# Row maxima sent from ScalarE, piece loads with the dimension outermost, values projected four tiles at a time

## The chip, the cores and the metric

The program runs on the eight cores of one Trainium2 chip. Cores 0 to 3 (one die) work on the first sequence of the batch, cores 4 to 7 (the other die) on the second. Every core computes the whole of layer 0 for its sequence of 1024 tokens and its own quarter of the last layer's output. The cores do not talk to each other. The metric is the device time of the slowest core, in microseconds (us), as the median of several executions.

The engines of one core are named as in the profile: PE (TensorE matmuls), PEld (its weight loads), DVE (VectorE), ACT (ScalarE), POOL (GpSimd) and SP (SyncE, which only issues DMA transfers here).

## The reference

Two layers, each an attention block whose result is gated by a feed-forward block: `x = x + s * silu(g)`. What the change touches is the attention of layer 0, which exists twice, once for `s` and once inside `g`:

```
xn = layernorm(x)                                   # x: 2 x 1024 x 128
# s: relative attention, 16 heads of dimension 8, not causal
scores = (Q K^T + Q . rel_k[clip(j - i, -32, 32)]) / sqrt(8)
s = (softmax(scores) (V + rel_v[clip(j - i, -32, 32)])) Wo + b_o
# g: causal attention, 16 heads of dimension 8, on layernorm(xn) * g + b
att = softmax(where(causal, q k^T / sqrt(8), -inf));  y = (att v) Wp + bp
h = xn + y;  g = h + mixture_of_experts(layernorm(h))
```

Layer 1 (linear attention and adapters) comes behind it and is not touched.

## The kernel before, in words

`stage_attention` holds all of the work here, from the start of the program to about 425 us. It goes through 32 heads: causal heads 0 to 9, then the 16 relative heads 10 to 25, then causal heads 26 to 31. Queries and keys stand as three bfloat16 pieces each, in 96 rows of the tiles `q` and `ks` (six combinations of pieces, 8 rows each); three more rows of `q` hold the negated row maxima, so that the second scoring already yields score minus maximum. Each tile has four slots (`RING`), one for each of four heads in turn.

Every head is scored twice:

- The first scoring (`score_piece`, L1053, tiles `h_a_ps`) gives DVE the scores in pieces of up to 512 columns. DVE finds the row maxima (`find_max`, L882 and L902), joins them (`negate_max`), PE transposes them (`turn_max`, L1065), DVE copies the transposed maxima to `h_neg_maxT` (`keep_turned`, L935), and a DMA carries them into the three rows of `q`: `maxima(n)`, issued by SP, L541.
- The second scoring (`score_keys`, L1080 and L1082, for causal heads, `score_pair` for relative ones, tiles `h_b_ps`) goes to ACT, which takes the exponentials (L855) into `h_probs`; PE weighs the values with them (`weigh_values`, L1148). A head's second scoring waits for its maxima (`pe.wait_ge(max_in[...])`).

The first scoring runs two to three heads ahead. Tables written out in the code fix which pieces stand beside which row `j` of which head (`EARLY`, `share`, `MAX_AT`, `LATE_MAX_AT`, `EARLY_MAX_AT`); `max_at` is the row of head n beside which the maxima of head n + 1 are turned: row 2 for causal heads, row 4 for relative ones, rows 4, 4 and 3 for heads 0 to 2.

SP issues in program order. For each head n it waits until head n - 1 has weighed its values, loads the pieces of head n + 3 (`load_head`, L255 and L257: six transfers for a causal head, nine for a relative one), stores a window, then waits for the maxima of head n + 1 and sends them, and then stores cut pieces (L551), tables (L596), and loads table rows (`load_rel`, L285) or gathered windows (`load_by_rel`, L319). The source of a piece load is described with the copy (3, 2 or 1 of them) outermost, then the 8 rows of the head, then 1024 columns.

Ahead of head 0 stands a start phase. Projections are kept by ACT (`keep_job`); the split pieces of head 0 are loaded straight from SBUF (`load_first_head`, L268, twelve transfers of 8 rows), and the pieces of all causal heads go to DRAM (L574) and come back for head 1 and later. Then PE works through eight tiles of 128 tokens. For each tile `project_tile` makes four relative tables (L1172, kept by ACT at L810) and the values of both attentions (L1182, L1183 into `h_o_ps`, kept by ACT at L816, one tile at a time). Two tiles come first, then one after every three pieces of the first scoring of heads 0 and 1 (`TABLES_FIRST`, `PIECES_PER_TABLE`; 12 pieces of head 0, then 8 of head 1, with the maxima of head 0 turned after the 15th piece). The second scoring of head 0 begins at 46.86 us.

Of the kernel before, what the change touches and what calls it, by code (L numbers as in the profile page):

```python
# [126 lines left out]
def is_relative(n):  # L127

    return FIRST_R <= n < FIRST_R + H
# [111 lines left out]

def load_head(sp, G, M, n, parts=range(PIECES)):

    u, relative = n % RING, is_relative(n)
    q_array, k_arrays = (0, (1, 2)) if relative else (3, (4,))
    piece_size = P * S

    def rows(array, piece, step, count):
        return bass.AP(M.split.tensor, (array * PIECES + piece) * piece_size + head_of(n) * (DK * S),
                       [[step, count], [S, DK], [1, S]])  # L250

    for piece in parts:

        r, reps = (0, 3 * DK, 5 * DK)[piece], PIECES - piece
        sp.dma_start(G.q[r:r + reps * DK, u, :], rows(q_array, 0, piece_size, reps)).then_inc(G.loaded[u], 16)  # L255
        for i, array in enumerate(k_arrays):
            sp.dma_start(G.ks[r:r + reps * DK, u, i, :], rows(array, piece, 0, reps)).then_inc(G.loaded[u], 16)  # L257


def load_first_head(sp, G, pieces, a):  # L260

    for piece in range(PIECES):

        r = (0, 3 * DK, 5 * DK)[piece]
        for i in range(PIECES - piece):
            rows = slice(r + i * DK, r + (i + 1) * DK)
            out, source = (G.ks[rows, 0, 0, :], piece) if a else (G.q[rows, 0, :], i)
            sp.dma_start(out, pieces[0:DK, a, source, :]).then_inc(G.loaded[0], 16)  # L268


def loads_of(n):

    return PIECES * (3 if is_relative(n) else 2) if n else PIECES * (PIECES + 1)


def loads_until(n):

    return sum(16 * loads_of(m) for m in range(n % RING, n + 1, RING))

# [54 lines left out]
def stage_attention(nc, G, M):  # L334
# [22 lines left out]

    TABLES_FIRST = 2
    PIECES_PER_TABLE = 3

# [7 lines left out]
    def halves(n):  # L368

        return [(i, hf, hf * BANK, min((hf + 1) * BANK, S if is_relative(n) else (i + 1) * P))  # L370
                for i in range(NS) for hf in range(2) if is_relative(n) or hf * BANK < (i + 1) * P]

    def share(n):

        return [2] * NS if is_relative(n) else [2, 2, 2, 1, 1, 1, 2, 1]
# [8 lines left out]
    for n in range(HEADS):  # L384
        if n < len(EARLY):
            counts, max_at = EARLY[n], EARLY_MAX_AT[n]
        else:
            counts = share(n + 2) if n + 2 < HEADS else [0] * NS
            max_at = MAX_AT if not is_relative(n) else LATE_MAX_AT
        for j in range(NS):  # L390
            row, to_come = to_come[0:counts[j]], to_come[counts[j]:]
            if j == SUMS_AT and n >= 1:
                row.append(("sums", n - 1, 0))
            if j == max_at and n + 1 < HEADS:
                row.append(("max", n + 1, 0))
            beside[n, j] = row
            a_order += row
        if n + 1 >= len(EARLY):
            assert not to_come or to_come[0] == ("piece", n + 3, 0)
# [9 lines left out]
    with ExitStack() as ctx:  # L409
# [3 lines left out]
        def sem(name):  # L413
            return ctx.enter_context(nc.semaphore(f"h_{name}"))
# [24 lines left out]
        for name, shape in (("stats", (NT, 6)), ("mean_var", (NT, 2)), ("var", (2, NT)), ("std", (2, NT)),  # L439
# [46 lines left out]
        proj_kept = sem("proj_kept")  # L486
        v_projected = sem("v_projected")
        v_kept = sem("v_kept")
        max_in = [sem(f"max_in{i}") for i in range(RING)]
# [31 lines left out]

        jobs = [("proj", n // NCH, n % NCH) for n in range(len(plan) * NCH)] + [
            ("rel", t, g) for t in range(NT) for g in range(STRIPS)]
        PROJ_JOBS, SPLIT_JOBS = len(plan) * NCH, 2 * NCH

        def kept(n):

            if n < SPLIT_JOBS:
                return rest_made, n + 1
            return proj_kept, sum(len(plan[job[1]][2]) if job[0] == "proj" else 1 for job in jobs[SPLIT_JOBS:n + 1])  # L530

        def half_of(n):

            return jobs[n][1], slice(jobs[n][2] * BANK, (jobs[n][2] + 1) * BANK)

        @block.sync
        def _(sp):
            def maxima(n):

                sp.wait_ge(a_used, turn_of["max", n, 0] + 1)  # L540
                sp.dma_start(q[AROWS:SROWS, n % RING, :], neg_maxT[:, n % 2, :]).then_inc(max_in[n % RING], 16)  # L541

            def store_window(i):
# [33 lines left out]
            load_head(sp, G, M, 2)  # L577
            maxima(0)
            for n in range(HEADS):
# [7 lines left out]
                if is_relative(n - 1):  # L587
                    store_window(head_of(n - 1))
                if n + 1 < HEADS:
                    maxima(n + 1)  # L590
                if n in (1, 3, 5):
                    store_pieces(n // 2)
                for t in range(2 * n, min(2 * n + 2, NT)):

                    sp.wait_ge(*kept(PROJ_JOBS + (t + 1) * STRIPS - 1))
                    sp.dma_start(bass.AP(M.rel.tensor, t * P * RROW + RPAD, [[RROW, P], [1, H * NREL]]),  # L596
                                 G.rel_sb[:, t, :, :].rearrange("p h r -> p (h r)")).then_inc(G.rel_stored, 16)
# [19 lines left out]
        def _(pool):  # L617
            cut_link = chained(pool, cut_chain)

            def prepare(n):  # L620
# [5 lines left out]
                if n == FIRST_R:  # L626
                    pool.wait_ge(slots_ready, 2)
                for slots in (vs, vs_before, vs_beyond) if is_relative(n) else (vs,):
                    nc.gpsimd.tensor_tensor(slots[:, n % RING, :, 0:DK], values[:, head_of(n), :, :],  # L629
                                            bias.unsqueeze(1).to_broadcast([P, NS, DK]), ALU.add  # L630
                                            ).then_inc(values_ready, 1)
# [73 lines left out]
            for u in range(RING):  # L705
# [3 lines left out]
                                        channel_multiplier=1).then_inc(slot_ready, 1)  # L709

            for t in range(NT):

                pool.wait_ge(*kept(PROJ_JOBS + (t + 1) * STRIPS - 1))
                nc.gpsimd.tensor_copy(G.rel_last[:, :, t], G.rel_sb[:, t, :, NREL - 1]).then_inc(slot_ready, 1)

            pool.wait_ge(v_kept, NT)
            for n in range(3):
                prepare(n)
            for n in range(HEADS):
# [25 lines left out]
        def _(act):  # L745
# [15 lines left out]
            def keep_sums(n):  # L761
                act.wait_ge(pv_done, n * NS + NS)
                nc.scalar.copy(sumT[:, :, :], o_ps[:, :, :]).then_inc(sum_kept, 1)

            def place_far():

# [33 lines left out]
            def keep_job(n):  # L800
# [3 lines left out]
                act.wait_ge(projected, n + 1)  # L804
                if kind == "proj":
                    for out, bias, scale in plan[a][2]:
                        nc.scalar.activation(out[:, c * BANK:(c + 1) * BANK], ps[:, :], ACT.Identity, bias=bias,
                                             scale=scale).then_inc(proj_kept, 1)
                else:
                    nc.scalar.copy(G.rel_sb[:, a, c * RHEADS:(c + 1) * RHEADS, :], ps[:, 0:RW].rearrange(  # L810
                        "p (h r) -> p h r", r=NREL)).then_inc(proj_kept, 1)

            def keep_values(t):

                act.wait_ge(v_projected, t + 1)
                nc.scalar.copy(G.v_both[:, :, t, :], o_ps[:, :, :].rearrange("p i (h d) -> p (i h) d", d=DK)  # L816
                               ).then_inc(v_kept, 1)

# [17 lines left out]
            second_piece(1)  # L836
            first_piece(3)
            second_piece(2)
            keep_normalized(0)
            second_piece(3)  # L840
            keep_normalized(1)
            for n in range(SPLIT_JOBS, PROJ_JOBS):
                keep_job(n)
            for t in range(NT):
                for g in range(STRIPS):
                    keep_job(PROJ_JOBS + t * STRIPS + g)
                keep_values(t)
            for n in range(HEADS):
                for j in range(NS):
# [8 lines left out]
                    if j == 0 and n >= 1:  # L858
                        keep_sums(n - 1)
                    if (n, j) == (FIRST_R + H, NS - 1):  # L860
                        place_far()
# [171 lines left out]
        def _(pe):  # L1033
# [126 lines left out]
            def job(n):  # L1160
# [4 lines left out]
                ps = job_ps[n % len(job_ps)]  # L1165
                if kind == "proj":
                    name, src, _outs = plan[a]
# [7 lines left out]
            def project_tile(t):  # L1175

                for g in range(STRIPS):
                    job(PROJ_JOBS + t * STRIPS + g)
                if t >= 1:

                    pe.wait_ge(v_kept, t)
                nc.tensor.matmul(o_ps[:, 0, :], xnT[:, t * P:(t + 1) * P], G.mat("r_v"), start=True, stop=True)  # L1182
                nc.tensor.matmul(o_ps[:, 1, :], h1T[:, t * P:(t + 1) * P], G.mat("c_v"), start=True, stop=True  # L1183
                                 ).then_inc(v_projected, 1)

# [42 lines left out]
            pe.wait_ge(*kept(len(jobs) - 1))  # L1228
            pe.wait_ge(v_kept, NT)
            pe.wait_ge(ones_in, 16)  # L1230
# [1280 lines left out]
def recurrent_block_kernel(nc, out, **ins):  # L2511
# [11 lines left out]
    with ExitStack() as ctx:  # L2523
# [31 lines left out]
        views, at = {}, 0  # L2555
        both = sum(H * NS * width for width in (VCOLS, DK))
        G.v_both = spare[:, both:both + 2 * H * NS * DK].rearrange("p (h t d) -> p h t d", h=2 * H, t=NS)
        for name, width in (("att", VCOLS), ("yc", DK), ("v_rel", DK), ("v_causal", DK)):
# [112 lines left out]
```

## Time and profile before

| | us |
|---|---|
| median of the three runs | 650.28 |
| lowest and highest run | 640.23 and 681.18 |
| the profiled execution's own time | 641.12 |
| its span on the slowest core (core 2) | 639.4 |
| spans of all cores | 627.8 to 639.4 |

Busy on core 2: PE 589.0 us (92% of the span), DVE 492.1 (77%), ACT 432.7 (68%), POOL 253.2 (40%).

In a row of the timeline the first number is when a group of instructions started, the second how long it took (SPq: how long the queue of SP was at it), then engine, source line, operation, what was written from what was read, and in brackets how long the engine had been idle and who released it. In a row of windows each engine has its busy time in the stretch and its number of instructions; behind them stand the granted TensorE clock (1.00 is 2.4 GHz, 0.50 is 1.2 GHz), the mean busy share of the 16 DMA engines, and GB/s.

### The profile page before, as it was taken

Reading aid. Unit: us, or ns where it says so; the run is one execution under the profiler, and the core shown is the slowest. Engines: PE = TensorE matmul, PEld = TensorE weight load, DVE = VectorE, ACT = ScalarE, POOL = GpSimd, SP = SyncE. Lnnn points to the kernel's source line nnn. Section 1 sums busy time; section 2 is a strip of 40 time slices with the busy share of each in tenths; the row PEclk is TensorE's granted clock in tenths of the full one; section 3 lists DMA queues with packets and bytes.
Section 4 is the critical chain, followed back from the end, with each engine's and each line's share of the span. In section 5 each row is a group of like instructions: output and inputs, shape, how many; then the busy total and the mean of one; then the engine's idle time right before and its main releaser. Section 6 shows DMA issues by size and latency. Waiting matters only on the chain. (4 is left out here: it accounts for less than half of the span.)

```text
span 639.4 us, 14711 instructions; the slowest of 8 cores (627.8 to 639.4 us)
## 1 busy us (share of the span) xinstructions
PE 589.0 (92%) x5522; PEld 365.3 (57%) x5522; DVE 492.1 (77%) x1508; ACT 432.7 (68%) x732; POOL 253.2 (40%) x259
## 2 busy tenths in 40 slices
PE   5889999899999999999999998988998999889996
PEld 2455555444555555555555554556776777468794
DVE  6368887698888887888887577658689999877663
ACT  4756555346777777777777875646978788566623
POOL 4115459820565566766650002243119634110000
PEclk9879999799999999999999999889999999989999
DMA  4212574200334434443332325651092311000000
GB/s 139 87 62 84 207 233 143 62 28 20 119 120 133 152 130 151 143 124 118 120 122 69 114 68 125 123 123 34 3 305 97 109 56 34 1 2 1 1 2 10
DMA packets 65926, 60.26 MB, mean 94 GB/s; under 512 B 19976, under 2 KB 55583, under 8 KB 65727
## 3 DMA queue, kind: packets, MB, share of 16 engines
q1 hardware_dynamic: 65855, 59.32, 30.8%
q8 instruction: 44, 0.72, 0.5%
q14 instruction: 27, 0.22, 0.1%
HBM read 37.40 MB, written 21.46 MB: 92 GB/s over the span
## 5 line engine op out<-in xcount | busy, mean ns | idle before, releaser
L855 ACT ACTIVATE h_probs<-h_b_ps 128x1024 f32<-128x1024 f32 (+7 forms) x256 | 210.9, 838 | 116.1 <-PE h_b_ps L1082 63.7
L902 DVE TENSOR_REDUCE h_part_max<-h_a_ps 128x1 f32<-128x512 f32 (+4 forms) x320 | 151.3, 499 | 15.6 <-PE h_a_ps L1053 15.6
L1053 PE MATMUL h_a_ps<-ks,q 96*128 96x512 bf16 (+3 forms) x544 | 145.5, 331 | 9.5 <-DVE h_part_max L902 7.3
L882 DVE TENSOR_REDUCE h_part_max<-h_a_ps 128x1 f32<-128x512 f32 (+1 forms) x192 | 101.0, 553 | 44.1 <-PE h_a_ps L1056 25.0
L1148 PE MATMUL h_o_ps<-h_probs,vs 128*32 128x256 f32 (+7 forms) x1280 | 113.2, 314 | 0.3
L1053 PEld LDWEIGHTS h_a_ps<-ks,q 96*128 96x128 bf16 x544 | 49.7, 99 | 61.5 <-DVE h_part_max L902 28.6
L1091 PE MATMUL h_b_ps<-q,ks 99*128 99x128 bf16 (+2 forms) x448 | 80.0, 289 | 0.0
L896 DVE CUSTOM_DVE_ANT_0 h_near<-h_a_ps,rel_rows 128x160 f32<-128x160 f32 (+2 forms) x160 | 48.5, 303 | 23.1 <-PE h_a_ps L1053 23.1
L1080 PE MATMUL h_b_ps<-q,ks 99*128 99x512 bf16 (+1 forms) x192 | 54.4, 342 | 8.4 <-DMA q<-h_neg_maxT 7.5
L1642 DVE TENSOR_TENSOR e_mid_pair<-e_mid,e_mid_pair 128x512 fp32r<-128x512 f32 x64 | 55.6, 913 | 6.0 <-ACT e_mid_pair L1527 5.4
L1091 PEld LDWEIGHTS h_b_ps<-q,ks 99*128 99x128 bf16 x448 | 37.1, 100 | 38.3 <-issue 25.9
L1148 PEld LDWEIGHTS h_o_ps<-h_probs,vs 128*32 128x32 f32 x1280 | 46.8, 111 | 21.1 <-ACT h_probs L855 7.9
L758 ACT ACTIVATE h_win<-h_near,h_neg_terms 128x192 f32<-128x192 f32 (+1 forms) x128 | 56.5, 442 | 0.0
L629 POOL TENSOR_TENSOR vs<-results,rows 128x64 f32<-128x64 f32 x32 | 10.1, 320 | 108.2 <-PE h_o_ps L1148 107.9
L1524 ACT ACTIVATE e_mid<-e_bank,cols 128x512 f32<-128x512 f32 x64 | 43.8, 684 | 12.2 <-PE e_bank L1823 8.9
L1842 PE MATMUL e_bank<-e_mid_pair,e_w_pair 128*128 128x512 f32 x192 | 48.1, 399 | 3.8 <-POOL e_w_pair L1451 2.1
L1148 PE MATMUL h_o_ps<-h_probs,x 128*32 128x256 f32 x384 | 51.5, 382 | 0.0
L1148 PE MATMUL h_o_ps<-h_probs,mixer 128*32 128x256 f32 x384 | 51.3, 383 | 0.0
L1823 PE MATMUL e_bank<-e_h2T_pair,e_w_pair 128*128 128x512 f32 x192 | 47.2, 393 | 0.2 <-ACT e_mid L1524 0.2
L1842 PEld LDWEIGHTS e_bank<-e_mid_pair,e_w_pair 128*128 128x128 f32 x192 | 35.4, 188 | 14.7 <-DVE e_mid_pair L1642 3.2
L1527 ACT CAST e_mid_pair<-e_mid 128x512 fp32r<-128x512 f32 x64 | 39.8, 621 | 2.1
L1823 PEld LDWEIGHTS e_bank<-e_h2T_pair,e_w_pair 128*128 128x128 f32 x192 | 35.7, 188 | 9.0 <-issue 0.8
(349 smaller groups left out, 1063.0 us busy)
## 6 DMA issues: line engine op xcount, KB each, us to landing
rel_rows<-rel SPq DMA_DIRECT2D x16, 768.0 KB, 5.4
window<-h_win SPq DMA_DIRECT2D x16, 768.0 KB, 5.7
rel<-by_distance SPq DMA_DIRECT2D x8, 520.0 KB, 5.4
e_w<-in_exp_w SPq DMA_DIRECT2D x16, 256.0 KB, 4.0
by_distance<-gates SPq DMA_DIRECT2D x8, 512.0 KB, 4.2
by_distance<-window SPq DMA_DIRECT2D x8, 504.0 KB, 5.7
by_distance<-in_mats SPq DMA_DIRECT2D x1, 2647.5 KB, 14.1
split<-h_win SPq DMA_DIRECT2D x3, 768.0 KB, 4.4
```

The source lines that it names most:

```text
L758: nc.scalar.activation(win_sb[head % 2][:, i, w0:w1], near[:, head % NEAR_RING, i, w0:w1], ACT.Exp, bias=neg_terms[:, n % NEAR_RING, i, 0: ...
L855: nc.scalar.activation(probs[:, j, lo:S], b_ps[j % 2][:, lo:S], ACT.Exp).then_inc(exp_done, 1)
L882: last = nc.vector.tensor_reduce(parts[:, hf:hf + 1], ps[:, 0:hi - lo], AX.X, ALU.max)
L896: last = nc.vector.tensor_tensor_reduce(near[:, head % NEAR_RING, i, w:w + end - first], ps[:, first - lo:end - lo], rel[:, n % RING, i, w ...
L902: last = nc.vector.tensor_reduce(parts[:, part:part + 1], ps[:, a - lo:b - lo], AX.X, ALU.max)
L1053: last = nc.tensor.matmul(ps[:, a - lo:b - lo], lhs, ks[0:AROWS, u, kind, a:b], start=(m == 0), stop=False, skip_group_check=True)
L1080: nc.tensor.matmul(ps[:, a:b], ks[0:SROWS, u, 0, j * P:(j + 1) * P], q[0:SROWS, u, a:b], start=True, stop=False, skip_group_check=True)
L1091: last = nc.tensor.matmul(b_ps[j % 2][:, a:b], ks[0:SROWS, u, kind, j * P:(j + 1) * P], q[0:SROWS, u, a:b], start=not own, stop=False, ski ...
L1148: last = nc.tensor.matmul(out, slots[:, n % RING, j, :], weights, start=(j == 0), stop=(j == NS - 1), skip_group_check=True)
L1642: nc.vector.tensor_tensor(mid_pair[:, unit % 2, 1, k, :], mid[:, k, :], mid_pair[:, unit % 2, 0, k, :].bitcast(F32), ALU.subtract).then_in ...
L1823: last = nc.tensor.matmul(bank[k][:, :], w1_pair[:, e % 2, i, k * P:(k + 1) * P], h2T_pair[:, j, c * BANK:(c + 1) * BANK], start=(m == 0), ...
L1842: last = nc.tensor.matmul(bank[4 + unit % 4][:, :], w2_pair[:, e % 2, i, k * D:(k + 1) * D], mid_pair[:, unit % 2, j, k, :], start=(k == 0 ...
```

## The change

Three things are changed, and one that follows from them:

1. **Maxima.** `maxima(n)` leaves SP. ACT sends them (`send_maxima`): those of head 0 after the start phase's last copy, those of head n + 1 behind the exponential of row `max_at(n) + 1` of head n.
2. **Piece loads.** `load_head` describes its source with the 8 rows of a head outermost and the copies inside; the rows of `q` and `ks` stand in the new order on both sides of the product. `load_first_head` makes the same layout with three transfers in place of six for each of the two tiles.
3. **Start phase.** The values are projected four tiles to one PSUM bank, as jobs of the same ring of four banks as the tables (`VALUES_AFTER`: behind tables 0 and 1 the causal values, behind tables 5 and 6 the relative ones), and ACT copies 128x512 at a time. One table comes first, then one after every two pieces. The separate hand-over through `h_o_ps` is gone. ACT keeps the first half of `xnT` one step earlier.
4. POOL prepares the values of heads 0 to 2 ahead of its eight small copies of the tables' last column.

The core of the diff:

```diff
 def load_head(sp, G, M, n):
...
-                       [[step, count], [S, DK], [1, S]])
+                       [[S, DK], [step, count], [1, S]])
...
 def load_first_head(sp, G, pieces, a):
     for piece in range(PIECES):
-        r = (0, 3 * DK, 5 * DK)[piece]
-        for i in range(PIECES - piece):
-            rows = slice(r + i * DK, r + (i + 1) * DK)
-            out, source = (G.ks[rows, 0, 0, :], piece) if a else (G.q[rows, 0, :], i)
-            sp.dma_start(out, pieces[0:DK, a, source, :]).then_inc(G.loaded[0], 16)
+        reps = PIECES - piece
+        if a:
+            out, source = G.ks[piece_rows(piece), 0, 0, :], pieces[0:DK, a, piece, :].unsqueeze(1).to_broadcast(
+                [DK, reps, S])
+        else:
+            out, source = G.q[piece_rows(piece), 0, :], pieces[0:DK, a, 0:reps, :]
+        sp.dma_start(out, source).then_inc(G.loaded[0], 16)
...
-    TABLES_FIRST = 2
-    PIECES_PER_TABLE = 3
+    TABLES_FIRST = 1
+    PIECES_PER_TABLE = 2
+    VALUES_AFTER = {0: ("c_v", 0), 1: ("c_v", 1), 5: ("r_v", 0), 6: ("r_v", 1)}
...
         @block.sync
-                if n + 1 < HEADS:
-                    maxima(n + 1)
...
         @block.scalar
+            def send_maxima(n):
+                act.wait_ge(a_used, turn_of["max", n, 0] + 1)
+                act.dma_start(q[AROWS:SROWS, n % RING, :], neg_maxT[:, n % 2, :]).then_inc(max_in[n % RING], 16)
...
+            send_maxima(0)
             for n in range(HEADS):
                 for j in range(NS):
...
+                    if j == max_at(n) + 1 and n + 1 < HEADS:
+                        send_maxima(n + 1)
```

The program order on PE at the beginning of the start phase, before (L1172 are the tables of one tile, L1182 and L1183 its values, L1053 with L1056 a piece of the first scoring):

```order
L1172 MATMUL h_b_ps<-h_near,rel_rows 128x260 x4
L1182 MATMUL h_o_ps<-mats,h_probs 128x128
L1183 MATMUL h_o_ps<-mats,h_probs 128x128
L1172 MATMUL h_b_ps<-h_near,rel_rows 128x260 x4
L1182 MATMUL h_o_ps<-mats,h_probs 128x128
L1183 MATMUL h_o_ps<-mats,h_probs 128x128
L1053 MATMUL h_a_ps<-ks,q 128x128
```

And the same place of the changed kernel, where L1192 are the tables, L1183 is the values and L1065 with L1068 a piece:

```order
L1192 MATMUL h_b_ps<-h_near,rel_rows 128x260 x4
L1183 MATMUL h_b_ps<-mats,h_probs 128x128 x4
L1065 MATMUL h_a_ps<-ks,q 128x128
L1068 MATMUL h_a_ps<-mask_ij,identb 128x128
L1065 MATMUL h_a_ps<-ks,q 128x256
L1068 MATMUL h_a_ps<-mask_ij,identb 128x128
L1192 MATMUL h_b_ps<-h_near,rel_rows 128x260 x4
L1183 MATMUL h_b_ps<-mats,h_probs 128x128 x4
```

The first piece moved ahead by one table, and the values of four tiles stand together behind a table. The numbers of the matmuls for values do not change: sixteen in all.

The queue of SP at the beginning of the main loop, before (L255 and L257 load pieces of heads 2 and 3, L541 sends maxima, L596 stores tables):

```order
L255 DMA q<-split 8x1024
L257 DMA ks<-split 8x1024
L541 DMA q<-h_neg_maxT 3x8x128 [waits h_a_used]
L255 DMA q<-split 24x1x1024
L257 DMA ks<-split 24x1x1024
L255 DMA q<-split 16x1x1024
L257 DMA ks<-split 16x1x1024
L255 DMA q<-split 8x1024
L257 DMA ks<-split 8x1024
L541 DMA q<-h_neg_maxT 3x8x128 [waits h_a_used]
L596 DMA rel<-by_distance 128x1040 [waits h_proj_kept] x2
```

In the changed kernel the sends have left this queue, and ACT has them. The queue of ACT in head 5 (L865 are the exponentials, L777 is the send of head 6's maxima):

```order
L865 ACTIVATE h_probs<-h_b_ps 128x1024
L772 COPY h_sumT<-h_o_ps 128x256
L865 ACTIVATE h_probs<-h_b_ps 128x896
L865 ACTIVATE h_probs<-h_b_ps 128x768
L865 ACTIVATE h_probs<-h_b_ps 128x640
L777 DMA q<-h_neg_maxT 3x8x128
L865 ACTIVATE h_probs<-h_b_ps 128x512
```

What moved is the transfer alone; the exponentials keep their order, and so does every instruction of DVE.

## Rows read from the trace of the kernel before

**Rows 1.** Cores: span and mean granted clock.
```profile
core 1: 627.8 us, clock 0.992
core 2: 639.4 us, clock 0.978
```

**Rows 2.** Windows, core 2: busy PE, PEld, DVE, ACT, POOL; clock, DMA share, GB/s.
```profile
26.00:40.00 14.00, 11.56 (x92) 7.08 (x91) 6.87 (x18) 10.44 (x33) 1.28 (x6) 1.00 0.40 135
40.00:48.00 8.00, 8.00 (x43) 4.66 (x44) 3.81 (x9) 3.09 (x10) 1.62 (x7) 0.58 0.15 43
90.00:130.00 40.00, 35.57 (x407) 18.89 (x403) 29.80 (x96) 19.84 (x34) 34.42 (x33) 0.91 0.43 123
130.00:385.00 255.00, 245.35 (x2755) 132.76 (x2747) 208.11 (x816) 191.38 (x305) 114.84 (x108) 1.00 0.35 108
```

**Rows 3.** Waits of PE over the span: total us, times, longest.
```profile
PE h_b_ps L1080 <- DMA q<-h_neg_maxT: 7.5, 6, 2.9
PE h_a_ps L1053 <- DVE h_part_max L902: 7.3, 31, 0.5
```

**Rows 4.** Timeline of PE, start phase and first row of head 0.
```profile
36.66 0.72 PE L1172 MATMUL h_b_ps<-h_near,rel_rows 32*128 32x260 f32 x8
...
40.00 0.23 PE L1053 MATMUL h_a_ps<-ks,q 96*128 96x128 bf16 x1 [1.98 <-DMA ks<-split]
...
43.91 1.25 PE L1172 MATMUL h_b_ps<-h_near,rel_rows 32*128 32x260 f32 x8
...
46.86 0.63 PE L1080 MATMUL h_b_ps<-q,ks 99*128 99x512 bf16 x1
```

**Rows 5.** Timeline of ACT, start phase.
```profile
19.81 0.59 ACT L785 COPY h_probs<-h_a_ps 128x512 f32<-128x512 f32 x1
...
27.32 1.29 ACT L810 COPY by_distance<-h_b_ps 128x260 f32<-128x260 f32 x4
...
35.30 1.21 ACT L810 COPY by_distance<-h_b_ps 128x260 f32<-128x260 f32 x4 [0.41 <-PE h_b_ps L1172]
...
46.35 0.37 ACT L816 COPY results<-h_o_ps 128x256 f32<-128x256 f32 x1
```

**Rows 6.** Timeline of SP's queue, start phase.
```profile
19.65 4.09 SPq L268 DMA_DIRECT2D q<-h_probs  x6
...
27.86 0.97 SPq L574 DMA_DIRECT2D split<-h_probs  x2
...
33.85 0.76 SPq L255 DMA_DIRECT2D q<-split  x1
...
37.20 0.29 SPq L257 DMA_DIRECT2D ks<-split  x1
```

**Rows 7.** Timeline of PE, first rows of heads 1, 6, 8 and 29.
```profile
55.89 0.60 PE L1080 MATMUL h_b_ps<-q,ks 99*128 99x512 bf16 x2 [0.68 <-DMA q<-h_neg_maxT]
...
100.58 0.60 PE L1080 MATMUL h_b_ps<-q,ks 99*128 99x512 bf16 x2 [1.50 <-DMA q<-h_neg_maxT]
...
120.25 1.03 PE L1080 MATMUL h_b_ps<-q,ks 99*128 99x512 bf16 x2 [2.93 <-DMA q<-h_neg_maxT]
...
399.17 0.60 PE L1080 MATMUL h_b_ps<-q,ks 99*128 99x512 bf16 x2 [1.76 <-DMA q<-h_neg_maxT]
```

**Rows 8.** Timeline of SP's queue: the maxima of heads 1 and 8 are sent.
```profile
53.93 0.74 SPq L541 DMA_DIRECT2D q<-h_neg_maxT  x1
...
115.45 0.75 SPq L541 DMA_DIRECT2D q<-h_neg_maxT  x1
```

**Rows 9.** Windows, core 2, as rows 2: before and after the wait of head 8.
```profile
118.00:119.00 1.00, 0.00 (x0) 0.00 (x0) 0.50 (x3) 0.00 (x0) 0.92 (x2) 1.00 0.13 50
122.00:126.00 4.00, 4.00 (x32) 1.92 (x28) 3.29 (x14) 2.33 (x4) 3.43 (x6) 0.50 0.09 27
```

**Rows 10.** Timeline of ACT in a relative head: its first rows after idle time.
```profile
186.65 1.02 ACT L855 ACTIVATE h_probs<-h_b_ps 128x1024 f32<-128x1024 f32 x1 [1.09 <-PE h_b_ps L1109]
...
189.87 1.02 ACT L855 ACTIVATE h_probs<-h_b_ps 128x1024 f32<-128x1024 f32 x1 [0.41 <-PE h_b_ps L1109]
```

## What was predicted, blind

> **What bounds the kernel now.** I read the cores first: the slowest, core 2, has the lowest clock and is 11.6 us behind the fastest [rows 1], though both do the same work. So part of the time is made of waits that differ from core to core and of a lower clock. Then the windows of core 2: from 130 to 385 us, the relative heads, PE is busy 245.35 of 255.00 us at full clock, DVE 208.11, ACT 191.38 [rows 2]. PE sets the pace there, and the change removes none of its work; this stretch stays. Time can come only from where PE waits or runs slowly. The waits name two causes: 7.5 us in 6 waits for the maxima's DMA, and 7.3 us in 31 short ones for DVE [rows 3]. The second belongs to the order of pieces, which isn't changed. Besides, the start phase has PE idle for 1.98 us until the pieces of head 1 land, and begins head 0 only at 46.86 [rows 4]. Two stretches show a lowered clock: 0.58 from 40 to 48, and 0.91 from 90 to 130 [rows 2], of which 122 to 126 stands at 0.50, the lower of the two levels, 1.2 GHz, right behind the longest wait [rows 7, 9].
>
> **Start phase.** Now: ACT copies one tile's tables in 1.21 us, its last copy of values ends at 46.35 + 0.37 = 46.72, and PE begins head 0 at 46.86 [rows 4, 5]. PE went at full clock until the 1.98 us wait; behind it a tile's table matmuls take 1.25 us in place of 0.72 [rows 4].
>
> New: the first loads are six transfers, not twelve. Six take 4.09 us of SP's queue, 0.68 each [rows 6], so q takes 2.0 us and ks as much: the stores of the split begin at 19.65 + 4.1 = 23.75 in place of 27.86. The distance from there to the first load of head 1 is 33.85 - 27.86 = 5.99, to the last issue of its six another 37.20 + 0.29 - 33.85 = 3.64, and to PE's release 40.00 - 37.49 = 2.5 [rows 4, 6]: head 1 is there at 23.75 + 5.99 + 3.64 + 2.5 = 35.9. ACT has 8 x 1.21 us of tables and 4 copies of values of 128x512, for which the nearest row is a copy of the same shape, 0.59 [rows 5]: 27.32 + 9.7 + 2.4 = 39.4 if it never waits. Seven tables stand ahead of head 1's first piece, so with 2 us for each later step this piece comes at about 36.5, and the load is hidden with 0.6 us to spare. What is late next is the maximum of head 0. DVE's work of the phase is 6.87 + 3.81 = 10.7 us [rows 2], less than ACT's; its last pieces of head 0 end at about 37.5, chain, transpose and copy bring it to 38.9, and ACT, done at 39.4, sends. From issue to PE's release a send took 55.89 - 53.93 = 1.96 us [rows 7, 8]. So head 0 starts at 41.4 at best. I add 0.8 for PE and DVE handing pieces to each other in between, and take 42.2: 4.7 us earlier. Bounds: 5.5 if nothing is lost; nothing, if the clock falls in the phase, since at 1.25 us a table, about as much for values and pieces twice as slow, PE needs over 2 us a tile. Besides, the first 1.2 us of head 0 ran at half clock: 0.6 us. Against it I put 1.5 us, half of what a lowered clock over 6 us would cost (3.0), as PE is busy for only some three quarters of the new phase. Sum: **-3.8**.
>
> **Maxima off SP's queue, loads over more DMA engines.** Head 8's maxima were issued at 115.45, right behind nine loads of a relative head in the same queue, and released PE 4.8 us later, at 120.25, where head 1's send took 1.96 [rows 7, 8]. In between the DMA engines were busy for a share of 0.13, which is two of sixteen, at 50 GB/s [rows 9]: few engines draining a backlog of piece loads, and the send behind them. The Trainium skill (DMA: Bandwidth & Descriptors, Why a DMA increments its semaphore by 16 and not by 1) says that such a transfer runs on as many engines as divide the slowest dimension of both sides, so 3 or 2 before and 8 now; the trace agrees with its 0.13.
> After the change a send leaves at once and meets a third of the backlog. I expect the waits of heads 6, 8 and 29 to go: 1.50 + 2.93 + 1.76 = 6.2 us [rows 7]. The 0.68 us of head 1 stays: its send did not stand behind loads. Sum: **-6.2**, bounds 0 and, with all of rows 3 but head 1's part, -6.8.
>
> **Clock behind these waits.** 0.91 over 40 us is 7.2 us at half rate, 3.6 us lost; 122 to 126 is the middle of it [rows 2, 9]. With the wait of 2.93 gone I take back 2.9 of it, and 1.1 behind head 29's. Sum: **-4.0**, bounds 0 and -5.
>
> **What ACT pays.** 31 sends in the main loop. SP's queue is at one for 0.75 us [rows 8]; ACT's price has no row. Lower bound nothing (the queue issues while an exponential runs), upper bound 0.75 each. In relative heads ACT waits 1.09 us ahead of row 6 and 0.41 ahead of the next head [rows 10], so up to 1.5 us a head is hidden there; in causal heads it has more idle time. The nearest row is SP's: 0.75, nearly all covered. **+0.5**, bounds 0 and 5.
>
> **Rest.** The last gathers no longer wait for sends, and the last head's closing work is released some 0.4 us earlier: **-0.4**. Nothing behind the attention is touched. `keep_normalized` one step earlier and POOL's order move nothing that is waited for: ACT's split copies end together as before, and POOL's values are needed only once head 0 is weighed.
>
> **Sum.** -3.8 - 6.2 - 4.0 + 0.5 - 0.4 = -13.9 us. The profiled execution took 641.1 (span 639.4), which gives 627.2, and I say 627.0. The median shown, 650.3, lies 9 us above that execution, within a spread of 640.2 to 681.2 that the trace does not explain; my sum is made against 641.1.
>
> **Rivals.**
> A. The start phase gives nothing. For it: ACT, PE and DVE now hand over more tightly, PE idles in between, and a lowered clock (1.25 for 0.72) makes PE the bound at over 2 us a tile. Against it: PE held full clock from 26 to 40 [rows 2]. Time: 641.1 - 13.9 + 3.8 = 631.0.
> B. The sends stay late. SP, no longer held by them, now issues bulk stores and table loads right ahead of the sends of heads 5 to 7 and 29, on the same engines. Against it: the long wait of head 8 fell where the engines were nearly idle. The waits and their clock stay: 641.1 - 13.9 + 10.2 = 637.4. The Trainium skill (DMA: Bandwidth & Descriptors, Issuing engines are not separate DMA queues) speaks for it: issuing from another engine saves only issue time.
> C. Both together, the change does nothing: 641.
> D. Slower. ACT is stopped by each send: it also waits there until DVE has copied the maxima, and exponentials behind it wait. With 1.5 us covered a head, it decides only from above 1.5 us a send; at 2.5 us it is 31 x 1.0 = 31 us, 658. Against it: SP's 0.75.
> E. More than forecast, all waits and clock losses gone on every core: 621.
>
> **How the numbers follow.** Forecast (623 to 631) 0.58, A 0.18, B 0.13, C 0.04, D 0.05, E 0.02. The range takes in the forecast, A, B and E and leaves C, D and little else out: 618 to 640. About 2% is what a measurement of this kernel can tell from no change; 2% under 641.1 is 628.3, and 2% under the median is 637.3. Faster: 0.50 of the forecast, E, and a small part of A should the comparison lie nearer the median: 0.56. Same: the rest of the forecast and of A, B and C: 0.39. Slower: D, 0.05.
>
> **What would show it.** Right: head 0's second scoring (L1092) starts near 42; the piece of head 1 does not wait for its DMA; waits of PE for `q<-h_neg_maxT` sum to about 1.3 us; 90 to 130 us has clock 1.00; ACT's idle time shrinks without PE waiting for L865 more than before. Wrong: 0.50 clock between 30 and 45 (A); long waits for the maxima in heads 5 to 8 (B); ACT idle "issue" time ahead of L865 behind each send (D).

## The result and the profile after

The changed kernel is a little slower: a median of 646.75 us (642.97 to 648.11) beside 642.32 us for the kernel before on the same chips, ratio **1.0075 [1.0051, 1.0100]**. The prediction, 627.0 us with a range of 618 to 640, missed on the side of its rivals B and C, and went beyond both: the interval lies above 1. Runs in which one die was disturbed are left out of every ratio here, not of the medians beside them.

The profiled execution took 646.97 us, 5.85 more than the 641.12 of the kernel before. Its slowest core is again core 2, as in [rows 1]; the fastest one is 12.1 us ahead:

```profile
core 2: 645.3 us, clock 0.981
...
core 6: 633.2 us, clock 0.995
```

Windows of core 2, columns as in [rows 2]:

```profile
26.00:40.00 14.00, 13.56 (x98) 9.15 (x99) 6.58 (x16) 10.10 (x32) 2.02 (x9) 1.00 0.40 131
40.00:48.00 8.00, 5.63 (x34) 2.80 (x34) 4.09 (x12) 2.42 (x7) 5.12 (x7) 0.84 0.41 153
48.00:90.00 42.00, 38.09 (x413) 20.27 (x410) 29.49 (x85) 20.69 (x35) 11.27 (x12) 0.87 0.30 109
90.00:130.00 40.00, 34.95 (x426) 19.16 (x425) 28.43 (x84) 20.87 (x36) 30.92 (x29) 0.96 0.51 145
130.00:385.00 255.00, 246.24 (x2748) 132.83 (x2747) 209.92 (x830) 188.89 (x297) 123.51 (x115) 1.00 0.35 107
```

The relative heads (130 to 385) are as before. The lowered clock has moved: [rows 2] had it from 40 to 48 (0.58) and from 90 to 130 (0.91), now it stands mostly between 48 and 90 (0.87). The kernel before has there:

```profile
48.00:90.00 42.00, 41.06 (x517) 22.88 (x514) 35.71 (x105) 25.69 (x43) 21.65 (x20) 1.00 0.46 163
```

That stretch had been clean, and now PE is idle in it for 3.91 of 42 us in place of 0.94. The waits of PE say for what; they answer to [rows 3]:

```profile
PE h_b_ps L1092 <- DMA q<-h_neg_maxT: 13.2, 9, 3.1
PE h_a_ps L1065 <- DVE h_part_max L914: 7.3, 31, 0.5
```

The waits for the maxima have not gone from 7.5 to 1.3 us, they have grown to 13.2. The long ones before the relative heads, with the place in the timeline of PE (heads 0, 1, 2, 5 and 7, then the first row behind the attention):

```profile
46.49 1.01 PE L1092 MATMUL h_b_ps<-q,ks 99*128 99x512 bf16 x2 [1.83 <-DMA q<-h_neg_maxT]
...
57.60 0.61 PE L1092 MATMUL h_b_ps<-q,ks 99*128 99x512 bf16 x2 [0.68 <-DMA q<-h_neg_maxT]
...
69.58 1.03 PE L1092 MATMUL h_b_ps<-q,ks 99*128 99x512 bf16 x2 [3.12 <-DMA q<-h_neg_maxT]
...
101.26 0.60 PE L1092 MATMUL h_b_ps<-q,ks 99*128 99x512 bf16 x2 [2.44 <-DMA q<-h_neg_maxT]
...
120.59 1.04 PE L1092 MATMUL h_b_ps<-q,ks 99*128 99x512 bf16 x2 [2.45 <-DMA q<-h_neg_maxT]
...
432.42 1.94 PE L1780 MATMUL e_bank<-ident,results 128*128 128x128 f32 x8 [1.58 <-PEq L414]
```

Head 0 gained only 0.37 us on the 46.86 of [rows 4], and heads 0, 2, 5 and 7 wait where they had not (head 2 had waited 0.15 us). Heads 6 and 8 no longer wait, and head 29 waits 1.20 us in place of 1.76. The 32 copies of the maxima by DVE give a ledger through the program; their start times in the two timelines, in us, are:

| maxima of head | 0 | 1 | 2 | 3 | 5 | 6 | 8 | 9 | 31 |
|---|---|---|---|---|---|---|---|---|---|
| before | 42.73 | 53.70 | 62.70 | 70.84 | 87.04 | 95.33 | 113.58 | 128.44 | 412.6 |
| after | 42.86 | 55.41 | 64.41 | 78.54 | 95.08 | 105.97 | 126.82 | 136.31 | 419.6 |
| late by | 0.1 | 1.7 | 1.7 | 7.7 | 8.0 | 10.6 | 13.2 | 7.9 | 7.0 |

So the loss is there by head 3. Heads 5 and 7 add 5 more, and the long wait of head 8 in the kernel before [rows 7], which is gone, gives that back. The largest step, 6 us, is head 2. Its place in the queues, SP's first, then DVE's copy and ACT's send:

```profile
62.53 0.39 SPq L562 DMA_DIRECT2D split<-h_win  x1
62.96 1.53 SPq L604 DMA_DIRECT2D rel<-by_distance  x2
...
64.41 0.20 DVE L947 COPY h_neg_maxT<-h_a_ps 24x128 bf16<-24x128 bf16 x1
...
64.64 0.73 ACTq L777 DMA_DIRECT2D q<-h_neg_maxT  x1
```

and the windows behind the send, and behind the wait (columns as in rows 2):

```profile
64.00:68.00 4.00, 2.46 (x35) 1.39 (x31) 3.08 (x7) 1.15 (x3) 0.00 (x0) 1.00 1.06 382
70.00:74.00 4.00, 4.00 (x31) 2.12 (x30) 2.25 (x7) 2.14 (x3) 2.18 (x3) 0.50 0.07 19
74.00:78.00 4.00, 3.90 (x30) 1.70 (x29) 1.92 (x9) 1.46 (x3) 3.86 (x3) 0.73 0.55 212
```

The send leaves 0.23 us after DVE's copy, as wanted. But SP has issued the store of pieces and two table stores up to two microseconds ahead of it. All engines are then busy (share 1.06, at 382 GB/s), and the send lands at 69.58, 4.94 us after its issue, where [rows 7, 8] had 1.96 for head 1. PE waits 3.12 us and then works at 0.50, its lower level of 1.2 GHz, and at 0.73. Eight microseconds at these clocks lose 0.50 x 4 + 0.27 x 4 = 3.1 us; with the wait it is 6.2, the step of 6.0 in the ledger. (The Trainium skill, DMA: Bandwidth & Descriptors, Issuing engines are not separate DMA queues, says that transfers run on the same 16 engines and interleave whichever engine issues them; the trace agrees: this send, issued by ACT, still landed only after 4.94 us, behind SP's bulk.)

The other new waits have bulk in the same place. Two table stores were issued at 41.88, 1.2 us ahead of head 0's send. For heads 5 and 7 SP's two loads of table rows and ACT's send go out together; here head 5:

```profile
95.26 1.28 SPq L288 DMA_DIRECT2D rel_rows<-rel  x2
95.31 0.73 ACTq L777 DMA_DIRECT2D q<-h_neg_maxT  x1
```

This send lands at 101.26, 5.95 us after its issue; head 7's takes 5.96.

The start phase, in the timeline of ACT, answers to [rows 5]:

```profile
28.97 1.21 ACT L829 COPY by_distance<-h_b_ps 128x260 f32<-128x260 f32 x4 [0.33 <-PE h_b_ps L1192]
30.59 0.58 ACT L822 COPY results<-h_b_ps 128x512 f32<-128x512 f32 x1 [0.41 <-PE h_b_ps L1183]
...
41.60 1.21 ACT L829 COPY by_distance<-h_b_ps 128x260 f32<-128x260 f32 x4 [0.33 <-PE h_b_ps L1192]
...
43.09 1.34 ACTq L777 DMA_DIRECT2D q<-h_neg_maxT  x1
```

and ACT's waits between 26 and 43 us (total, times, longest):

```profile
ACT by_distance L829 <- PE h_b_ps L1192: 2.5, 6, 0.6
ACT results L822 <- PE h_b_ps L1183: 2.0, 4, 0.7
```

In SP's queue the six first loads answer to [rows 6]:

```profile
19.91 2.22 SPq L276 DMA_DIRECT2D q<-h_probs  x3
22.24 2.10 SPq L276 DMA_DIRECT2D ks<-h_probs  x3
24.39 0.98 SPq L585 DMA_DIRECT2D split<-h_probs  x2
...
30.55 0.68 SPq L261 DMA_DIRECT2D q<-split  x1
```

The copies begin 1.3 us earlier than in rows 5 and the pieces of head 1 are loaded 3.3 us earlier; PE doesn't wait for them any more. Yet ACT ends at 42.8, as it waits 4.5 us in ten places for PE, and the maxima of head 0 are copied at 42.86, as late as before.

### The profile page after: what moved, and what is told of

The parts are those of the page before. It is cut to its first block and busy times, and to the rows that moved or that the text cites. A ratio compares the mean times of both kernels' runs of the same rounds, so it can differ in the third digit from the quotient of the medians.

```text
span 645.3 us, 14702 instructions; the slowest of 8 cores (633.2 to 645.3 us)
## 1 busy us (share of the span) xinstructions
PE 590.8 (92%) x5522; PEld 365.6 (57%) x5522; DVE 490.5 (76%) x1508; ACT 432.5 (67%) x728; POOL 252.0 (39%) x259
## 5 line engine op out<-in xcount | busy, mean ns | idle before, releaser
L865 ACT ACTIVATE h_probs<-h_b_ps 128x1024 f32<-128x1024 f32 (+7 forms) x256 | 212.2, 838 | 127.1 <-PE h_b_ps L1094 71.1
L1065 PE MATMUL h_a_ps<-ks,q 96*128 96x512 bf16 (+3 forms) x544 | 145.7, 329 | 8.2 <-DVE h_part_max L914 7.3
L1065 PEld LDWEIGHTS h_a_ps<-ks,q 96*128 96x128 bf16 x544 | 49.4, 98 | 62.7 <-DVE h_part_max L914 29.3
L1092 PE MATMUL h_b_ps<-q,ks 99*128 99x512 bf16 (+1 forms) x192 | 55.5, 347 | 14.6 <-DMA q<-h_neg_maxT 13.2
L1538 ACT ACTIVATE e_mid<-e_bank,cols 128x512 f32<-128x512 f32 x64 | 43.8, 684 | 12.2 <-PE e_bank L1837 8.9
```

What stands on the lines that cost most here:

```text
L865: nc.scalar.activation(probs[:, j, lo:S], b_ps[j % 2][:, lo:S], ACT.Exp).then_inc(exp_done, 1)
L1065: last = nc.tensor.matmul(ps[:, a - lo:b - lo], lhs, ks[0:AROWS, u, kind, a:b], start=(m == 0), stop=False, skip_group_check=True)
L1092: nc.tensor.matmul(ps[:, a:b], ks[0:SROWS, u, 0, j * P:(j + 1) * P], q[0:SROWS, u, a:b], start=True, stop=False, skip_group_check=True)
```

## The experiments

**One change at a time.** The diffs are against the kernel before, or the changed one where said. First the sends go back to SP in the changed kernel, at their old place in its queue:

```diff
         @block.sync
+            maxima(0)
             for n in range(HEADS):
...
+                if n + 1 < HEADS:
+                    maxima(n + 1)
                 if n in (1, 3, 5):
                     store_pieces(n // 2)
...
-                    if j == max_at(n) + 1 and n + 1 < HEADS:
-                        send_maxima(n + 1)
```

> The changed kernel with the sends of the maxima back on SP, at their old place in its queue (behind the piece loads of head n + 3, ahead of stores of split pieces, of tables and of table loads). Order theory (what costs time is that bulk transfers now enter the DMA engines ahead of a send): the waits of PE for q<-h_neg_maxT fall from 13.2 us in 9 to the 7.5 us of before or less, since the piece loads ahead of a send are spread over more engines; ratio to before 0.985 to 0.998. Issuer theory (ACT's queue pays 0.73 us a send and exponentials behind it are late): also under 1.0, but the waits for the maxima would stay near 13 us. Layout theory (piece loads with the dimension outermost are what hurts): ratio stays near 1.0075.

Measured: 633.57 us, ratio 0.9903 [0.9865, 0.9942]. Against the changed kernel's 1.0075 that is 1.7% for the sends alone. PE's waits, then head 2 in SP's queue and in PE's timeline:

```profile
PE h_b_ps L1092 <- DMA q<-h_neg_maxT: 4.7, 6, 1.5
```
```profile
60.88 0.78 SPq L557 DMA_DIRECT2D q<-h_neg_maxT  x1
61.71 0.47 SPq L567 DMA_DIRECT2D split<-h_win  x1
62.23 1.50 SPq L612 DMA_DIRECT2D rel<-by_distance  x2
...
62.88 0.61 PE L1092 MATMUL h_b_ps<-q,ks 99*128 99x512 bf16 x2 [0.17 <-DMA q<-h_neg_maxT]
```

The same three transfers now stand behind the send, and it lands in 2.00 us in place of 4.94. SP's wait for the maxima had also held the bulk back; the change took it away with the send.

Then the reverse, the kernel before with its sends moved to ACT and nothing else:

```diff
-                if n + 1 < HEADS:
-                    maxima(n + 1)
...
+                    if j == at + 1 and n + 1 < HEADS:
+                        send_maxima(n + 1)
```

> The kernel before with only the sends moved to ACT, at the rows of the changed kernel. Order theory: long waits of 2 to 4 us appear behind table stores and split stores at heads 2 to 7, ratio 1.005 to 1.012. Issuer theory: the same ratio, but idle time of ACT marked issue of 0.3 us or more per head and no longer waits for the maxima. Layout theory: ratio 0.99 to 1.0, since the sends alone are harmless.

Measured: 655.41 us, 1.0245 [1.0207, 1.0283], with these waits of PE:

```profile
PE h_b_ps L1081 <- DMA q<-h_neg_maxT: 18.8, 10, 3.7
...
PE h_a_ps L1054 <- DMA ks<-split: 3.7, 1, 3.7
```

Moved alone, the sends cost 2.5%, twice the most that the order theory had put on it. Heads 0 and 2 wait 3.75 and 3.17 us here. The wait of 3.7 us for `ks<-split` comes ahead of the first send; the kernel before has 2.86 of it on the same core, 4, so most of it is no cost of the sends.

The kernel before with the new piece loads alone. The edit has two parts, the order of the dimensions in `load_head`, shown here, and six first loads for twelve in `load_first_head`:

```diff
-                       [[step, count], [S, DK], [1, S]])
+                       [[S, DK], [step, count], [1, S]])
```

> The kernel before with only the new source description of the piece loads and the six first loads for twelve. Order theory and issuer theory: the wait of head 8, behind nine loads, falls from 2.93 us to under 1 us and the wait for the pieces of head 1 shrinks from 1.98 us to near 0, since they are there about 3 us earlier; ratio 0.985 to 0.997. Layout theory: ratio above 1.003.

Measured: 627.46 us, 0.9808 [0.9774, 0.9842]; and once more, to have it beside later runs:

> The kernel before with only the new piece loads once more, on the chip of its three neighbours: 0.978 to 0.984 if the first figure of 0.981 holds.

Measured: 629.12 us, 0.9816 [0.9775, 0.9858]. This is the fastest kernel of the study. The first of the two in its waits, DVE's copy, SP's queue and PE's timeline:

```profile
PE h_b_ps L1083 <- DMA q<-h_neg_maxT: 3.3, 4, 1.8
```
```profile
40.39 0.21 DVE L938 COPY h_neg_maxT<-h_a_ps 24x128 bf16<-24x128 bf16 x1
...
43.32 0.59 PE L1083 MATMUL h_b_ps<-q,ks 99*128 99x512 bf16 x2 [0.58 <-ACT results L819]
...
109.95 0.80 SPq L544 DMA_DIRECT2D q<-h_neg_maxT  x1
...
113.35 0.76 PE L1083 MATMUL h_b_ps<-q,ks 99*128 99x512 bf16 x2 [1.76 <-DMA q<-h_neg_maxT]
```

Head 0 begins at 43.32, released by ACT's last values, as in the kernel before, where they ended at 46.72 [rows 5]. The waits fall from 7.5 to 3.3 us. The gain is larger than I had expected. Head 8's wait, expected under 1 us, is still 1.76 (1.06 in the second run). Two delays make it: the send leaves SP's queue at 109.95, 2.1 us after DVE's copy at 107.84, as the issues of nine loads stand ahead of it, and it then takes 3.4 us to land in place of 4.8. No run has one of the edit's two parts without the other, so the 1.9% belongs to both.

The start phase alone (the changed kernel with old loads and the sends on SP):

> The kernel before with only the start phase of the change: values four tiles to a bank, one table first and then one per two pieces, ACT's earlier xnT copy, POOL's order. Sends on SP, old piece loads. From the runs so far (changed kernel with sends on SP 0.990, new loads alone 0.981) the start phase alone should cost about 0.9%: ratio 1.004 to 1.012, with the maxima of head 0 copied near 43 us. If the start phase is harmless and the two loss figures only differ by chance, 0.995 to 1.002.

Measured: 647.86 us, 1.0078 [1.0043, 1.0113]. Its slowest core in the windows, and DVE's copy of the maxima of head 0:

```profile
26.00:40.00 14.00, 12.10 (x64) 6.76 (x63) 3.85 (x8) 5.66 (x17) 1.59 (x7) 0.56 0.40 136
```
```profile
49.75 0.20 DVE L944 COPY h_neg_maxT<-h_a_ps 24x128 bf16<-24x128 bf16 x1
```

With twelve first loads a wait of 1.4 us for them comes ahead of the phase; it then runs at 0.56 of full clock, PE sets its pace, the maxima are copied at 49.75, where near 43 had been expected, and head 0 begins at 52.03. This is rival A's mechanism, on seven of the eight cores, with clocks of 0.52 to 0.76 from 26 to 40. Core 5 had the same wait (1.48 us), kept 1.00 and began head 0 at 46.38, so the wait alone doesn't explain the fall. The product of the three parts, 0.9808 x 1.0078 x 1.0245 = 1.013, is near the 1.0075 of all together.

**Order or issuer?** Two kernels part the engine that sends from what is ahead of the send. In the changed kernel SP waits, where it used to send, until the maxima have landed; ACT still sends:

```diff
+                if n + 1 < HEADS:
+                    sp.wait_ge(max_in[(n + 1) % RING], 16 * ((n + 1) // RING + 1))
                 if n in (1, 3, 5):
                     store_pieces(n // 2)
```

> The changed kernel, ACT still sends, but SP waits until the maxima of head n + 1 have landed before it stores split pieces and tables and loads table rows or gathered windows of head n. Order theory: the long waits go, PE waits for q<-h_neg_maxT sum to under 3 us in the main loop, ratio 0.98 to 0.995. Issuer theory: ACT still pays for each send, ratio stays at 1.005 or above.

Measured: 633.26 us, 0.9897 [0.9862, 0.9933], as good as with the sends on SP. PE's waits for the maxima, of which 3.2 us lie behind head 0, where under 3 had been expected:

```profile
PE h_b_ps L1094 <- DMA q<-h_neg_maxT: 3.8, 4, 1.3
```

And the kernel before with SP as the sender, but its bulk issued ahead of the send:

```diff
-                if n + 1 < HEADS:
-                    maxima(n + 1)
                 if n in (1, 3, 5):
                     store_pieces(n // 2)
...
                     load_rel(sp, G, M, FIRST_R + head)
+                if n + 1 < HEADS:
+                    maxima(n + 1)
```

> The kernel before, everything on SP, but the stores of split pieces and tables and the loads of table rows of head n stand ahead of the send of head n + 1's maxima. Order theory: what hurts is bulk in the DMA engines ahead of a send, whoever issues it; waits for the maxima of 2 to 4 us at heads 2, 4, 5, 7, ratio 1.01 to 1.025, as with the sends on ACT (1.0245). Queue theory (a send from ACT's own queue is served late, whatever stands ahead): ratio 1.0 to 1.005 here.

Measured: 663.4 us, 1.0313 [1.0258, 1.0368]. The loss is above the expected range. The long waits are at heads 2, 4, 5 and 7 (3.00, 3.60, 4.75 and 6.66 us), the heads that the order theory had named. Their sum, and the worst of them in SP's queue and PE's timeline:

```profile
PE h_b_ps L1080 <- DMA q<-h_neg_maxT: 21.6, 7, 6.7
```
```profile
122.66 1.00 SPq L285 DMA_DIRECT2D rel_rows<-rel  x2
123.72 2.35 SPq L541 DMA_DIRECT2D q<-h_neg_maxT  x1
...
132.74 1.03 PE L1080 MATMUL h_b_ps<-q,ks 99*128 99x512 bf16 x2 [6.66 <-DMA q<-h_neg_maxT]
```

The loss is there without ACT, and gone with ACT where the bulk is held. It is the order that costs, not the issuer; the queue theory, that a send from ACT's own queue is served late whatever stands ahead of it, falls. Nor does ACT pay much: over the changed kernel its queue is at a send for 0.73 us each (1.34 the first), and nine exponentials are late by at most 0.4 us, 1.7 us in all. PE waits for exponentials of causal heads for 1.4 us in all, beside 1.1 with the sends on SP.

**What the start phase costs.** The new loads with one part of the start phase each: its pacing (`TABLES_FIRST` 1, `PIECES_PER_TABLE` 2), or its values four tiles to a bank at the old pacing:

> The kernel before with the new piece loads and only the new pacing of the start phase (one table first, then one after every two pieces), values still tile by tile. If the pacing is what costs the start phase (seven tables with their values ahead of the last piece of head 0, where there were five): the maxima of head 0 are copied 2 to 4 us later than 40.4 us and the ratio is 0.985 to 0.992. If the grouping of the values is the cost: ratio stays at 0.981.

> The kernel before with the new piece loads and the values four tiles to a bank, at the old pacing (two tables first, then one per three pieces), sends on SP. With both parts of the start phase the ratio was 0.990, with the pacing alone 0.985, without either 0.981. If each part costs its share, this comes to about 0.985 and the maxima of head 0 are copied between 41 and 43 us; if the values alone are free or a gain, 0.975 to 0.981 and the copy stays near 40.4.

Measured: 633.4 us, 0.9849 [0.9802, 0.9897], and 633.0 us, 0.9881 [0.9833, 0.9928], beside 0.981 and 0.982 with neither. The copies of head 0's maxima, at 41.95 and 41.27, are 1.6 and 0.9 us later than 40.39; for the pacing 2 to 4 had been expected. The start of head 0's second scoring, as a mean over the eight cores of each profiled execution, orders them better than the ratios, whose intervals overlap:

| kernel | head 0 begins, mean (us) | ratio |
|---|---|---|
| before | 47.4 | 1 |
| new loads | 42.5 and 41.6 | 0.981, 0.982 |
| new loads, new pacing | 43.5 | 0.985 |
| new loads, values four to a bank | 43.8 | 0.988 |
| new loads, both (sends on SP) | 45.3 | 0.990 |
| changed kernel (sends on ACT) | 46.5 | 1.0075 |

The loads bring 5 to 6 us, each part of the start phase takes 1 to 2 back, together some 3, and the send by ACT 1.2 more.

**Can it be had together?** The new loads with the old start phase, sends on ACT, bulk held; then the same with head 0's send ahead of ACT's last table:

> The kernel before with the new piece loads and with ACT sending the maxima, where SP holds its bulk of head n until they have landed. Order theory: the sends from ACT are as good as from SP once nothing bulky stands ahead of them, and do not wait behind piece loads in the queue; ratio 0.975 to 0.983, at or below the 0.981 of the new loads alone. Queue theory: each of the 32 sends costs ACT's stream 0.73 us and a slower landing; ratio 0.985 to 1.0.

> The kernel with the new piece loads, sends on ACT and bulk held (ratio 0.988), but the send of head 0 stands behind the copies of table 6, not behind those of table 7. In that kernel the maxima were copied at 38.29, sent at 40.30 and released PE only at 42.96, a wait of 2.32 us with the clock at half behind it. If that first send is the only thing that ACT as sender costs, this comes to 0.978 to 0.983, level with the new loads alone; if the 31 later sends cost too, it stays at 0.985 or above.

Measured: 634.67 us, 0.9876 [0.9834, 0.9918], and 631.18 us, 0.9850 [0.9798, 0.9901]. In the first, ACT's queue and PE's timeline at head 0:

```profile
38.29 0.21 DVE L941 COPY h_neg_maxT<-h_a_ps 24x128 bf16<-24x128 bf16 x1
...
40.30 1.35 ACTq L765 DMA_DIRECT2D q<-h_neg_maxT  x1
...
42.96 1.01 PE L1086 MATMUL h_b_ps<-q,ks 99*128 99x512 bf16 x2 [2.32 <-DMA q<-h_neg_maxT]
```

DVE has the maxima at 38.5, but the send stands behind ACT's copies for 1.8 us, and PE waits 2.32. Sent earlier, head 0 begins at 42.70, released by ACT's values. Both ratios are above those of the new loads with SP as the sender, and the first lies in the range that its expectation had given to the queue theory. But these kernels differ from that one in the hold too. Last, holding the bulk with SP as the sender (it waits for the landing of what it has just sent):

> The kernel before with the new piece loads, sends on SP, and SP holding its bulk of head n until the maxima of head n + 1 have landed. Order theory: bulk issued right behind a send hardly delays that send, but it delays the piece loads and sends behind it, so the gain over the new loads alone is small: 0 to 3 us (ratio 0.977 to 0.981). Against it: gathers and loads issued later may be waited for themselves, up to 2 us, ratio 0.984.

Measured: 632.05 us, 0.9876 [0.9835, 0.9918], beside 0.9816 without the hold in the same runs; these intervals overlap. The row behind the attention, here first, and then in the run without the hold:

```profile
417.08 1.94 PE L1771 MATMUL e_bank<-ident,results 128*128 128x128 f32 x8 [3.95 <-PEq L412]
```
```profile
414.65 1.94 PE L1769 MATMUL e_bank<-ident,results 128*128 128x128 f32 x8 [2.04 <-PEq L412]
```

It gains nothing, where 0 to 3 us had been expected, and is near the worst case named there. This kernel and the one with ACT as the sender differ in nothing but the sender, and both come to 0.9876. So what they lose on the new loads alone, some 0.6% where the intervals overlap, goes with the hold, and ACT as the sender costs nothing that can be told within intervals of 0.4%. The traces show two waits that go with it. In all four kernels with a hold PE waits at the attention's end for 3.1 to 4.0 us, in the others for 1.6 to 2.1; and head 6 waits 1.35 to 1.83 us, where it does not wait with the new loads alone. Here it is with SP as the sender:

```profile
95.85 0.60 PE L1085 MATMUL h_b_ps<-q,ks 99*128 99x512 bf16 x2 [1.83 <-DMA q<-h_neg_maxT]
```

I take the wait at the attention's end for the last gathers being issued later; it wasn't tried by itself.

## Why the prediction was wrong, point by point

- **"After the change a send leaves at once and meets a third of the backlog", -6.2: the step that failed.** It leaves at once, and the old waits did go: 5.0 of the 6.2 us at heads 6, 8 and 29. But at heads 0 and 2 bulk has gone ahead of it, and at heads 5 and 7 it goes out together with it. These four waits come to 9.8 us, where 0.15 had been, and the sum went from 7.5 to 13.2 us, +5.7. I counted what SP's queue cost the send, and not what the send's wait in SP's queue kept from the DMA engines. Rival B had this mechanism, with a chance of 0.13, but its size was wrong: it let the old waits stay, where new ones came in heads that had none. The runs with the bulk held (1.0075 to 0.9897) and with the bulk first (1.0313) show it.
- **Clock behind these waits, -4.0: failed with it.** Length times what the clock is short of 1.00, summed over the windows from 40 to 130, is 3.4 + 0 + 3.6 = 7.0 us before and 1.3 + 5.5 + 1.6 = 8.4 after. From 90 to 130, where the sum had put 2.9 us, 2.0 came back; but 5.5 were lost from 48 to 90, behind the new waits of heads 0 and 2. Not every wait is followed by a lower clock: behind head 5's, of 2.44 us, it stood at 1.00 from 101 to 109. The 1.1 us behind head 29 had no row.
- **Start phase, -3.8: failed in "ACT ... if it never waits" and in "PE is busy for only some three quarters of the new phase".** Measured is 0.1 us later for the maxima of head 0, and 0.4 earlier for its second scoring. PE is busy for 13.56 of 14 us, where [rows 2] had 11.56, and ACT waits 4.5 us for it. The busy share alone doesn't explain the delay, as the new loads alone have 13.55 and begin head 0 earlier. My reading is that the values stand in one ring of banks with the tables and each job has to be made by PE in turn: one job of values takes PE 1.16 us. The runs show only that the pacing and the grouped values each bring head 0 later. The send leaves at once, 0.23 us behind the start of DVE's copy, but takes 1.34 us to issue, and lands 3.4 us after its issue in place of 1.96, behind two table stores and at a DMA share of 1.02 (44 to 45). The clock was not the reason in this kernel (1.00 from 26 to 40), though it was in the run of the start phase alone.
- **New piece loads: right in kind, small in my sum.** I gave them no term of their own. Head 1's load is hidden as worked out (its first issue came at 30.55, against 29.74 by my steps), and these loads alone bring 1.9%, with head 0 at 42.5 on the mean, about where I had put it with the whole new start phase (42.2). With them alone head 8 still waits 1.76 us, against the expectation of that run; in the changed kernel it does not.
- **ACT pays +0.5: right in kind.** 1.7 us of lateness, of which some 0.3 shows in PE's waits (1.4 beside 1.1 with the sends on SP). Rival D, ACT stopped by its sends, is not what made the kernel slower.
- **The middle, unchanged: right**, 246.24 us of PE beside 245.35.
- Of the range: it reached down to the case in which all goes well, and up only as far as "the waits stay". Moving a transfer in time past others can also make waits where there are none, and that side had no more than rival D's 0.05.

What stays open: why head 8's maxima take 3.4 us to land with the new loads (2.6 in the second run), at a share of the DMA engines of 0.08 around 112 us; what the order of the dimensions and the six first loads bring each by itself; and why the grouped values and the new pacing bring head 0 later.

## What to carry to other kernels

Before a small transfer that others wait for is moved to another issuer, list what stood behind it in the old queue: its wait was also the brake on that bulk, and both share the same DMA engines. Either keep the order (the small one first, or a wait for its landing ahead of the bulk) or leave it where it is. And cost a change of several parts one part at a time: here one part gave 1.9%, and the two others took 0.8% and 1.7 to 2.5%. A hold is not free either: with the order already right it cost 0.6% here, though the intervals overlap.

## What the runs showed of the hardware that was not expected

- A send of 6 KB issued right behind 1.8 MB of stores (one of 768 KB, two of 520 KB, within 2.1 us) lands after 4.9 us in place of 2.0, and after 9.0 us (123.72 to 132.74) behind six piece loads and two loads of table rows of 768 KB each.
- The first transfer that ACT issues takes its queue 1.34 us, the later ones 0.73; SP's take 0.78 at the same stage, but 2.35 where two loads of table rows stand right ahead.
- The eight rows outermost in a piece load's description in place of the copies, together with six first loads for twelve, is worth 1.9% of this kernel; no run parts the two.
